# Windowed attention, 1024 tokens a window: VectorE's read of a finished half of the value products moves from one unit's step to the step before it

### Which function is being tuned?

```python
qkv = (x @ qkv_w.T).reshape(B, N, 3, NUM_HEAD, hd).transpose(2, 0, 3, 1, 4)
q, k, v = (qkv[0], qkv[1], qkv[2])
attn = jnp.einsum('bhnd,bhmd->bhnm', q, k) * hd ** 0.5
bias = rel_table[rel_idx.reshape(-1)].reshape(N, N, NUM_HEAD).transpose(2, 0, 1)
attn = jax.nn.softmax(attn + bias[None], axis=-1)
out = jnp.einsum('bhnm,bhmd->bhnd', attn, v).transpose(0, 2, 1, 3).reshape(B, N, D)
return out @ proj_w.T + proj_b
# then: + x, layernorm, two linear layers without a nonlinearity, + the normalized value
```

### Which lines change?

`O_DONE` holds the steps in which VectorE reads a finished half. With `LAG` = 11 and `UNITS` = 32 they are 26 and 10 before, 25 and 9 after. The read stays the last thing in VectorE's step, behind the bias addition of line 1203, and keeps its waits for `group_done`, for the inverse row sums (`inv_in`) and for the projection of the half before.

```diff
-    O_DONE = [LAG + UNITS // 2 - 1, LAG - 1]
+    O_DONE = [LAG + UNITS // 2 - 2, LAG - 2]
```

### What does the profiler show before the change?

How to read it: one execution, slowest core, us unless ns; L and a number is a source line. 1 busy time by engine, 2 the same in 40 slices (tenths; PEclk the granted TensorE clock), 3 DMA queues, 4 the chain that set the end, 5 groups by cost and what they waited for, 6 DMA issues and landing times. The chain is left out here.

```text
span 4860.2 us, 121617 instructions
## 1 busy us (share of the span) xinstructions
PE 4539.0 (93%) x46974; PEld 3162.7 (65%) x46974; DVE 4064.8 (84%) x6656; ACT 3787.3 (78%) x6727; POOL 1296.5 (27%) x968
## 2 busy tenths in 40 slices
PE   2899999996999999999999999999999999999943
PEld 1577777774666666666666666666666666666623
DVE  5688888884888888888888888888888888888823
ACT  0577777774888888888888888888888888888844
POOL 0455555552122122212212221121222122122100
PEclk7899999997999999999999999999999999999976
DMA  7566666662222222222222222222222222222168
GB/s 234 138 160 160 160 162 162 161 156 69 67 69 71 65 69 72 68 67 71 69 67 70 70 69 64 70 70 68 71 69 69 65 68 72 70 67 69 54 283 363
DMA packets 501725, 499.97 MB, mean 103 GB/s; under 512 B 283613, under 2 KB 402473, under 8 KB 498473
## 3 DMA queue, kind: packets, MB, share of 16 engines
q1 hardware_dynamic: 483752, 438.19, 33.8%
q10 hardware_dynamic: 16400, 28.38, 1.6%
q0 software_dynamic: 1008, 25.69, 1.3%
HBM read 208.21 MB, written 78.27 MB: 59 GB/s over the span
## 5 line engine op out<-in xcount | busy, mean ns | idle before, releaser
L1203 DVE CUSTOM_DVE_ANT_0 g_probs<-g_s_ps,gbias 128x1024 f32<-128x1024 f32 x1568 | 1905.0, 1215 | 28.8 <-PE g_s_ps L1058 26.4
L1141 ACT ACTIVATE g_probs<-g_probs,row_min 128x1024 f32<-128x1024 f32 x1568 | 1796.7, 1146 | 18.5 <-DVE row_min L1203 17.4
L1038 PEld LDWEIGHTS g_t_ps<-ident,g_probs 128*128 128x128 f32 x12544 | 1401.9, 141 | 419.3 <-issue 249.3
L1038 PE MATMUL g_t_ps<-ident,g_probs 128*128 128x128 f32 x12544 | 1672.3, 276 | 0.4 <-ACT g_probs L1141 0.2
L1192 DVE COPY g_probs_t<-g_t_ps 128x512 f32<-128x512 f32 x1568 | 1077.0, 687 | 370.0 <-PE g_t_ps L1038 368.8
L1132 ACT ACTIVATE g_probs_t<-g_t_ps 128x512 f32<-128x512 f32 x1568 | 933.6, 595 | 490.2 <-PE g_t_ps L1038 487.3
L1058 PE MATMUL g_s_ps<-g_kstack,g_qstack 128*128 128x512 f16 x3136 | 934.3, 380 | 15.3 <-DMA g_qstack<-g_ql 14.7
L1081 PE MATMUL g_o_ps<-g_probs_t,g_vals 128*32 128x256 f32 x12544 | 838.8, 385 | 23.3 <-DVE g_att L1165 22.9
L1081 PEld LDWEIGHTS g_o_ps<-g_probs_t,g_vals 128*32 128x32 f32 x12544 | 335.7, 109 | 487.4 <-issue 248.5
L1254 POOL TENSOR_SCALAR fin<-g_y,out_b_g 128x512 f32<-128x512 f32 x98 | 153.5, 1566 | 830.5 <-issue 812.9
L1058 PEld LDWEIGHTS g_s_ps<-g_kstack,g_qstack 128*128 128x128 f16 x3136 | 306.9, 98 | 34.8 <-DMA g_qstack<-g_ql 15.0
(11 more groups left out here) (149 smaller groups left out, 5631.9 us busy)
## 6 DMA issues: line engine op xcount, KB each, us to landing
stack<-parts SPq DMA_DIRECT2D x1024, 98.0 KB, 2.3
chunk<-in_x SPq DMA_DIRECT2D x49, 512.0 KB, 8.2
strip<-in_x SPq DMA_DIRECT2D x32, 784.0 KB, 8.2
net<-done_strip SPq DMA_DIRECT2D x32, 784.0 KB, 4.4
tokens<-net SPq DMA_DIRECT2D x196, 128.0 KB, 2.7
g_kstack<-g_kh SPq DMA_DIRECT2D x392, 64.0 KB, 2.0
g_kstack<-g_kl SPq DMA_DIRECT2D x392, 64.0 KB, 2.0
g_qstack<-g_qh SPq DMA_DIRECT2D x392, 64.0 KB, 2.0
```

The source lines that it names most:

```text
L1038: mm = t.transpose(t_ps[:, k, m * P:(m + 1) * P], probs[:, u % BUFS, at:at + P], c["ident"][:, :])
L1141: a.activation(of, of, ACT.Exp, bias=row_min[:, u % BUFS:u % BUFS + 1], scale=-1.0, accum_out=row_sum[:, v % 2, u:u + 1]).then_inc(exp_don ...
L1203: v_.tensor_tensor_reduce(probs[:, s % BUFS, :], s_ps[:, b, :], c["gbias"][:, h, at:at + GW, :].rearrange("p r c -> p (r c)"), 1.0, 3.0e38 ...
```

### What were the times without the change?

| What | Value |
|---|---|
| median of 3 runs | 4862.13 us (4861.43 to 4867.13) |
| the profiled execution's own time | 4862.49 us |
| its span in the trace | 4860.2 us |
| TensorE matmuls busy | 4539.0 us, 93% |
| VectorE busy | 4064.8 us, 84% |
| ScalarE busy | 3787.3 us, 78% |
| GpSimd busy | 1296.5 us, 27% |
| TensorE busy from 2000 to 2350 us (inside the stage) | 347.63 of 350 us, granted clock 1.00 |
| reads of the finished half (line 1165) | 98, median 0.686 us, first start 1232.7, last 4643.8 us |

### What was predicted before the run?

The prediction took TensorE to bound this stage; 4862.1 us less the wait of 22.6 to 26 us gave 4838 us, with 4832 to 4847 us expected in 8 of 10 cases.

### Did it help?

Change in run time: -0.6%.

| | before | after |
|---|---|---|
| median, us | 4862.51 (4 runs: the three ahead of the prediction and one more, 4861.43 to 4867.13) | 4833.82 (4 runs, 4830.43 to 4834.43) |
| ratio | 1 | 0.994, 95% interval 0.9926 to 0.9954 |
| the profiled execution's time / span, us | 4862.49 / 4860.2 | 4830.43 / 4828.8 |
| TensorE busy, 2000 to 2350 us | 347.63 | 349.88 |
| waits of the value products for the read, listed from 1300 to 4600 us | 47, 21.7 us | none |

What follows compares the result with a forecast made beforehand.

Steps and rivals of the forecast that it cites:

- its only listed wait: TensorE's value products, 1300 to 4600 us: 47 waits for VectorE's read, 21.7 us in all, 0.46 us each.
- the whole wait: TensorE's wait for the read, 22.6 to 26 us, should come off the end, as nothing else is seen holding TensorE.
- the whole sum: TensorE's loss at one half per window, over 49 windows: 22.6 us at 0.46 us each, 26 us at 0.53.
- VectorE's idle 0.62 us: Between step 9's bias addition and step 10's copy; the moved read fits there, delaying the copy by at most some 0.1 us.
- The way to the other side: Late products hold read and copy: 0.35 us at 98 reads, 34 us against 22, 4874 us; slower by over 0.2%: 0.03.

### Why was the prediction right?

The kernel collects the value products of half a window in one PSUM bank, VectorE reads the finished half out of it, and the change does this read one step earlier. The main cause is the moment at which the PSUM bank of the finished half came free. In the old place VectorE's read ended after TensorE wanted to write the next half into the same bank: that delayed TensorE by 0.53 us a window at one half and by 0.06 us at the other, 29 us in all, and both delays are gone. With the read left early but its signal given only at the old place, by an added multiplication that doesn't touch the bank, the kernel took 4861.82 us, as much as before the change (4861.60 in the same series); with a multiplication of the same size added in the old place and the signal given by the early read, it took 4833.66 us, as much as after (4833.82).

- That TensorE bounds this stage, and that its only listed wait there was the one the change acts on, held: after the change it is busy for 349.88 of 350 us in the middle of the stage (347.63 before), and from 1300 to 4600 us no other wait is listed in its place.
- That the whole wait would come off the end held. The stage became 29.1 us shorter and the kernel 28.7 us faster (4862.51 to 4833.82), inside the forecast range of 4832 to 4847 us and 4.2 us below the 4838 us called likeliest. The gain is above the whole sum from which 4838 came (22.6 to 26 us); the range had room for it, the sum had not.
- The sum was given as 22.6 to 26 us, for the half whose products wait visibly. Its lower end, the listed idle time (0.46 us a wait), was too small. Its upper end, 49 times 0.53 us, came from the distance between the starts of the scores and of the products in one window (1.05 us where 0.52 is undisturbed), and was nearly right: with the second half's read moved alone, the stage became 25.4 us shorter, 48 times 0.53, for the first window has no half ahead of it. That one window gave the mean is partly luck of rounding: in the trace of before 46 of the 48 delays are 0.52 us, and two are 0.82 and 0.84 us, 25.5 us in all. The idle time is smaller than the loss because the record of the scores runs on past the undisturbed start of the products: in one window of the trace of before the scores start at 2045.58, their record ends 0.59 us later at 2046.17, and without the wait the products would have started 0.52 us later at 2046.10. 0.07 us of each loss were hidden under it, and 0.46 + 0.07 = 0.53, the mean of the 48. The ends of matmuls are modelled in these traces, and no run here tells whether the 0.07 us by which the scores' record overlaps undisturbed products come from that or are a real overlap.
- The term that was mis-sized is the other half. The prediction counted the loss "for one of its two halves" and nothing for the other. With the first half's read moved alone, the stage became 3.6 us shorter. In 48 windows its products had started 0.59 us behind the scores, just where the scores' record ends, and now start 0.53 us behind: 0.06 us each, which no idle time shows, 2.9 us. In the last window they were 0.82 us late, and 0.74 us of that were listed, behind the stretch that the prediction read. 25.4 + 3.6 = 29.0 us is the whole gain.
- That the read would fit into VectorE's idle 0.62 us, and delay the copy behind it by at most 0.1 us, held: the copy starts 1.13 us after the first transpose of its step in both kernels, so it is not delayed at all.
- The way to the other side, VectorE held up in its order by a read that waits for unfinished products, did not come about: after the change the products end 0.35 us before the read starts, at the second half (2032.39 and 2032.74) as at the first (2066.58 and 2066.93), and at none of the 98 reads is the distance shorter. The prediction had put it at 0.4 us. What such a hold would have cost, no run here shows. Of the 98 reads only one lists an idle time ahead of it for data, 6.5 us for the inverse row sums, at the end of the stage, where it was 6.2 us before.

### What carries over to other kernels?

When the busiest engine waits for a buffer to be released, look for an earlier idle gap of the releasing engine, behind the moment at which the data is complete, and put the release there; no work has to become shorter. Here a read that keeps VectorE from its next start for 0.60 us (2045.80 to 2046.40 before the change; 0.69 us by its own record) moved into 0.62 us of idle time, and two such reads bought 0.59 us a window on the bounding engine, while 67 us of additional VectorE work outside that wait cost nothing (4833.66 us with it, 4833.82 without). This stage has one bank for its value products, and the traces show that an early enough read of it hides behind other matmuls: after the change they fill the 3.12 us between the end of one half's products and the start of the next half's (2032.39 to 2035.51), and the read is over 2.08 us before that start. To size such a gain, compare the distance between the starts of two neighbouring instructions in disturbed and undisturbed steps rather than sum the listed idle time.

### What did the runs show of the hardware that was not expected?

- The list of waits left out 3.6 + 25.4 - 22.9 = 6.1 us of the 29.0 us that TensorE lost to this release (22.9 us being the listed sum over the whole stage), about a fifth, since the record of the instruction ahead covers the first 0.07 us of each delay; 48 of the first half's 49 delays, 0.06 us each, are not listed at all.
- A multiplication of 128 x 512 f32 elements took VectorE 0.686 us with one operand in PSUM (the read) and 0.687 us with both in SBUF (the extra multiplication), medians of 98 each: by these records the place of the operand made no difference.
- In the trace of before, TensorE's delayed products started 0.147 to 0.148 us behind the recorded end of the read that freed the bank (all 97 of them; 2046.49 and 2046.63 in one window), and with the signal moved to the added multiplication 0.146 to 0.147 us behind its end (all 97; 2045.90 and 2046.04 in one window). At the first half this is more than the whole delay of 0.06 us.
